# Attention and quantised linear layer on eight cores: fewer head pairs projected in place, half weights first, masks of two chunks on TensorE

### What does this kernel compute?

```python
Q, K, V = (split_heads(x @ w) for w in (qw, kw, vw))      # x: 4 x 2048 x 256, 16 heads of 16
score = einsum('bhqd,bhkd->bhqk', Q, K) / sqrt(256) - NEG * (1 - causal)
attn = einsum('bhqk,bhkd->bhqd', softmax(score), V)
x = layernorm(x + merge_heads(attn) @ ow)
xq, xs = mx_quantize(x)        # blocks of 32, nearest value of an FP6 grid
wq, ws = mx_quantize(weight)
x = layernorm(x + (xq * xs) @ (wq * ws).T + bias)
```

### What does the change do?

The first halves of the q and k weights are loaded ahead of everything else, the other halves after the inputs, and the edge mask is loaded and rounded later. Only head pairs 0 and 1, those of chunk 0, are lifted (six lifts instead of twelve); chunk 1 takes its queries and keys from the projection, and three projections, `("proj","q",0,0,0)` and `("proj","k",0,0,b)`, are new. The stacking transfers for these keys put only head pairs 2 and 3 in place. In chunks 1 and 2 the causal mask is added by TensorE, as a matmul of the identity with the edge after the two score matmuls of a diagonal piece, and VectorE reduces both halves at once. The model's constants are new, so the order changes.

```diff
 def pieces(n):
     qc = CHUNKS[n][1]
-    return [("piece", n, p, j, kc, min(CH, (2 * j + 2) * P - kc * CH))
-            for j in range(qc * BPC, (qc + 1) * BPC) for kc in range(j // 2 + 1) for p in range(PAIRS)]
+    turns = [(j, kc, p) for j in range(qc * BPC, (qc + 1) * BPC) for kc in range(j // 2 + 1) for p in range(PAIRS)]
+    if n == 0:
+        turns.sort(key=lambda turn: (turn[0] > 1, turn[2] if turn[0] < 2 else 0))
+    return [("piece", n, p, j, kc, min(CH, (2 * j + 2) * P - kc * CH)) for j, kc, p in turns]
...
-LOADED = {"k": (13000, 16700, 22500, 25700), "q": (7800, 29500), "v": 17400}
-QUEUE_FREE = 32000
+LOADED = {"k": (11000, 13500, 17300, 19800), "q": (8000, 22300), "v": 14800}
+QUEUE_FREE = 24500
...
-LIFT_LEAD, K_LEAD, Q_LEAD = 14515, 17211, 8702
+LIFT_LEAD, K_LEAD, Q_LEAD = 11212, 28547, 21543
...
-WAKE_FIRST, WAKE_LINEAR = 3, 3
+WAKE_FIRST, WAKE_LINEAR = 4, 3
...
-EARLIER, LATER = {"waiting": 851, "urgent": 300, "piece": 218, "score": 0, "pv": -100}, 145
-WAKE_TIME, WAKE_MARGIN, LATER_FRONT, SPACING = 215, 100, 0, 433
-MASKED = ()
-BEHIND, LEAD = 600, 4000
+EARLIER, LATER = {"waiting": 200, "urgent": 853, "piece": 166, "score": 1, "pv": -117}, 759
+WAKE_TIME, WAKE_MARGIN, LATER_FRONT, SPACING = 215, 100, -74, 0
+MASKED = (1, 2)
+BEHIND, LEAD = 553, 3574
...
-    jobs = [*lift("k", 1, 0, 1), *v(0), *lift("q", 0, 2), *lift("k", 0, 2), *lift("q", 0, 3), *lift("k", 0, 3),
-            *lift("k", 1, 2, 3), *v(1), *keys(0, 1), *asked(0, 1), *v(2), *v(3), *asked(1, 0), *keys(1, 0),
-            *asked(1, 1), *keys(1, 1)]
+    jobs = [*lift("k", 0, 1), *lift("k", 1, 0, 1), *asked(0, 0), *keys(0, 0), *v(0), *v(1), *keys(0, 1), *asked(0, 1), *v(2), *v(3),
+            *asked(1, 0), *keys(1, 0), *asked(1, 1), *keys(1, 1)]
...
-    first = [*lift("q", 0, 0, 1), *lift("k", 0, 0, 1)]
+    first = [*lift("q", 0, 0, 1), *lift("k", 0, 0)]
...
         def queries_ready(n, p):
-            return lifted("q", 0, n * PAIRS + p) if n < PAIRS else (queries_in[n], 2 * TERMS * LANDED)
+            return (queries_in[n], 2 * TERMS * LANDED) if n else lifted("q", 0, p)
         def keys_ready(g, p, kc):
             oc, d = divmod(g * PAIRS + p, OCP)
-            return lifted("k", kc, d) if oc == 0 and kc < 2 else (stacked[oc][kc], TERMS * LANDED)
+            return lifted("k", kc, d) if g == 0 and kc < 2 else (stacked[oc][kc], copies(oc, kc) * LANDED)
...
+            def half(t, src, oc):
+                return w[t][:, :, oc * P:(oc + 1) * P], by_block(src)[:, :, oc * P:(oc + 1) * P]
+            load(*half("q", qw, 0), q_in[0])
+            load(xqT[:, :, :CH], by_block(xq_t)[:, :, :CH], q_in[0])
             load(ident_raw, ident_d, ident_in)
+            load(*half("k", kw, 0), k_in[0])
+            load(*keys_of(0), k_in[0])
             load(edge_raw, edge_d[:, CH - 2 * P:], edge_in)
-            load(w["q"][:], by_block(qw), q_in[0])
-            load(xqT[:, :, :CH], by_block(xq_t)[:, :, :CH], q_in[0])
-            load(w["k"][:], by_block(kw), k_in[0])
-            load(*keys_of(0), k_in[0])
             load(*keys_of(1), k_in[1])
...
             load(cut[:], cut_d, cut_in)
+            load(*half("q", qw, 1), w_in["q"])
+            load(*half("k", kw, 1), w_in["k"])
...
+                    if oc + i == 0:
+                        for d in range(PAIRS, OCP):
+                            load(k_st[oc][rows, d, keys].bitcast(F32), parts[t][d:P:OCP, part].bitcast(F32), stacked[oc][kc])
+                    else:
+                        load(k_st[oc][rows, :, keys].bitcast(F32), parts[t][:, part].bitcast(F32), stacked[oc][kc])
```

More of the change, by code:

```diff
@@ L131 @@
 BANKS = 3
-def turn_of(oc, i):
-    return oc * QC + i
 def pieces(n):
     qc = CHUNKS[n][1]
-    return [("piece", n, p, j, kc, min(CH, (2 * j + 2) * P - kc * CH))
-            for j in range(qc * BPC, (qc + 1) * BPC) for kc in range(j // 2 + 1) for p in range(PAIRS)]
+    turns = [(j, kc, p) for j in range(qc * BPC, (qc + 1) * BPC) for kc in range(j // 2 + 1) for p in range(PAIRS)]
+    if n == 0:
+        turns.sort(key=lambda turn: (turn[0] > 1, turn[2] if turn[0] < 2 else 0))
+    return [("piece", n, p, j, kc, min(CH, (2 * j + 2) * P - kc * CH)) for j, kc, p in turns]
 PE_COLUMN, PAIR_OF_PASSES, PV_COLUMN, PV_FIXED, SWITCH = 0.4515, 858, 1.67, 20, 95
@@ L150 @@
 SIGNAL, BACK = 215, 160
-LOADED = {"k": (13000, 16700, 22500, 25700), "q": (7800, 29500), "v": 17400}
-QUEUE_FREE = 32000
-STACK_TIME, STAGE_TIME, QUERIES_TIME, LANDING = 6300, 1450, 3000, 2000
-LIFT_LEAD, K_LEAD, Q_LEAD = 14515, 17211, 8702
+LOADED = {"k": (11000, 13500, 17300, 19800), "q": (8000, 22300), "v": 14800}
+QUEUE_FREE = 24500
+STACK_TIME, STACK_HALF, STAGE_TIME, QUERIES_TIME, LANDING = 6300, 4000, 1450, 3000, 2000
+LIFT_LEAD, K_LEAD, Q_LEAD = 11212, 28547, 21543
 SHARED = ("shift", "sums", "turn_pair", "proj", "v")
@@ L249, in needs @@
         oc, d = divmod(g * PAIRS + p, OCP)
-        first = ("lift", "q", 0, d) if oc + qc == 0 else ("queries", n)
-        return first, ("lift", "k", kc, d) if oc == 0 and kc < 2 else ("stack", oc, kc)
+        first = ("lift", "q", 0, d) if n == 0 else ("queries", n)
+        return first, ("lift", "k", kc, d) if g == 0 and kc < 2 else ("stack", oc, kc)
     def piece_cost(item):
@@ L262, in gives @@
         return [("queries", n) for n, (g, qc) in enumerate(CHUNKS)
-                if n >= PAIRS and g // (NG // IC) == item[2] and qc == item[3]]
+                if n and g // (NG // IC) == item[2] and qc == item[3]]
     def due(item):
@@ L319, in do_job @@
             if t == "k":
-                landed[t] = done["stack", oc, 2 * i + b] = dma(low, STACK_TIME)
+                landed[t] = done["stack", oc, 2 * i + b] = dma(low, STACK_TIME if oc + i else STACK_HALF)
                 flat.append(("stack", *item[1:]))
@@ L329, in gives_chunks @@
     def gives_chunks(oc, i):
-        return [n for n, (g, qc) in enumerate(CHUNKS) if n >= PAIRS and g // (NG // IC) == oc and qc == i]
+        return [n for n, (g, qc) in enumerate(CHUNKS) if n and g // (NG // IC) == oc and qc == i]
     def ask(n):
@@ L337, in ask @@
             return
-        if any(("queries", m) not in flat for m in range(PAIRS, n)):
+        if any(("queries", m) not in flat for m in range(1, n)):
             return
@@ L343, in ask_all @@
     def ask_all():
-        for n in range(PAIRS, len(CHUNKS)):
+        for n in range(1, len(CHUNKS)):
             ask(n)
@@ L455, in plan @@
         do_job(0)
+    flat.append(("edge",))
     while s_next < NSTEP or pv_next < NSTEP:
@@ L539 @@
 LIFT_HIGHS = {item: sum(2 if e[1] == "q" else 1 for e in LIFTS[:k + 1]) for k, item in enumerate(LIFTS)}
+TURNS = {t: [item[2:] for item in ORDER if item[0] == "proj" and item[1] == t] for t in "qk"}
 STAGED = [item[1:] for item in ORDER if item[0] == "stage"]
@@ L611, in build @@
             sem(n) for n in ("v_in", "ident_in", "edge_in", "cut_in", "f_in", "bias_in", "late_in"))
+        w_in = {t: sem(f"w_{t}_in") for t in "qk"}
         filled = sem("filled")
@@ L702, in build, with copies @@
         w_tmp = [a[:, QB - IC:] for a in (quant, power, shifted)]
+        def copies(oc, kc):
+            return TERMS * (PAIRS if (oc, kc // 2) == (0, 0) else 1)
         def low_made(t, oc, i, b):
-            return low_ready[t], turn_of(oc, i) if t == "q" else 2 * (turn_of(oc, i) - 1) + b + 1
+            return low_ready[t], TURNS[t].index((oc, i, b)) + 1
         def parts_read(engine, t, oc, i, b):
+            oc, i, b = TURNS[t][TURNS[t].index((oc, i, b)) - 1]
             if t == "k":
-                turn, b = divmod(2 * turn_of(oc, i) + b - 1, 2)
-                oc, i = divmod(turn, QC)
-                engine.wait_ge(stacked[oc][2 * i + b], TERMS * LANDED)
+                engine.wait_ge(stacked[oc][2 * i + b], copies(oc, 2 * i + b) * LANDED)
             else:
-                oc, i = divmod(turn_of(oc, i) - 1, QC)
                 engine.wait_ge(q_stored, (STAGED.index((t, oc, i)) + 1) * LANDED)
@@ L774, in stack @@
                         sp.wait_ge(high_ready, HIGH_NUMBER[t, oc, i, b] + 1)
-                    load(k_st[oc][term * TERM_ROWS:(term + 1) * TERM_ROWS, :, kc * CH:(kc + 1) * CH].bitcast(F32),
-                         parts[t][:, part].bitcast(F32), stacked[oc][kc])
+                    rows, keys = slice(term * TERM_ROWS, (term + 1) * TERM_ROWS), slice(kc * CH, (kc + 1) * CH)
+                    if oc + i == 0:
[3 more added lines that the diff above has]
+                        load(k_st[oc][rows, :, keys].bitcast(F32), parts[t][:, part].bitcast(F32), stacked[oc][kc])
             def queries(n):
@@ L849, in proj @@
                     once(k_in[2 * i + b], 2 * LANDED if i + b == 0 else LANDED)
+                if oc:
+                    once(w_in[t], LANDED)
                 pe.wait_ge(*free_for(item))
@@ L1053, in _, with round_edge @@
             nc.scalar.activation(ident_r[:], ident_raw, ACT.Copy).then_inc(ident_set, 1)
-            act.wait_ge(edge_in, LANDED)
```

(8 more changed lines are left out.)

### What does the profiler show before the change?

One profiled execution on the slowest core, in us unless ns is written; L12 is line 12 of the kernel. 1 busy time (PEld: TensorE's weight loads), 2 busy tenths in 40 slices (PEclk: granted clock), 3 DMA queues, 4 the chain that ended last, 5 costly groups with the idle time before them and its releaser, 6 DMA issues. The chain is left out here.

```text
span 349.0 us, 5781 instructions; the slowest of 8 cores (342.3 to 349.0 us)
## 1 busy us (share of the span) xinstructions
PE 331.7 (95%) x2052; PEld 184.6 (53%) x2052; DVE 256.8 (74%) x525; ACT 190.1 (54%) x388; POOL 91.2 (26%) x123
## 2 busy tenths in 40 slices
PE   5799999999999999999999999999999998999784
PEld 2145377655564545545555454556554465675552
DVE  7352977798898889897778768776867179846764
ACT  2133333374375368664768775574876656756313
POOL 9700003234334110034240013331001413513432
PEclk9699999999999999999999999999999999999989
DMA  5940008475564660000116000000000000000001
GB/s 108 273 117 0 0 1 150 96 139 87 122 92 66 74 92 1 2 0 21 30 48 183 2 0 0 4 1 2 0 2 0 3 2 3 0 32 32 1 0 60
DMA packets 11004, 16.10 MB, mean 46 GB/s; under 512 B 1504, under 2 KB 5600, under 8 KB 10976
## 3 DMA queue, kind: packets, MB, share of 16 engines
q1 hardware_dynamic: 10976, 15.73, 22.0%
HBM read 8.26 MB, written 2.62 MB: 31 GB/s over the span
## 5 line engine op out<-in xcount | busy, mean ns | idle before, releaser
L1119 ACT ACTIVATE probs<-psum 128x512 f32<-128x512 f32 (+4 forms) x302 | 150.2, 558 | 79.3 <-PE psum L943 76.2
L1254 DVE TENSOR_REDUCE tops<-psum 128x2 f32<-128x1024 f32 x96 | 113.4, 1220 | 21.7 <-PE psum L911 21.1
L943 PE MATMUL psum<-q_st,k_st 128*128 128x512 f32 (+7 forms) x432 | 107.9, 347 | 0.0
L911 PE MATMUL psum<-k_st,q_st 126*128 126x512 f32 (+1 forms) x320 | 100.6, 404 | 1.1 <-DVE tops L1254 0.9
L943 PEld LDWEIGHTS psum<-q_st,k_st 128*128 128x128 f32 x432 | 67.4, 189 | 54.1 <-ACT probs L1119 35.9
L1392 POOL TENSOR_TENSOR probs<-probs,cut 128x256 uint32<-128x256 uint32 x64 | 47.9, 751 | 141.2 <-ACT probs L1119 141.1
L1249 DVE CUSTOM_DVE_ANT_0 psum<-psum,edge 128x256 f32<-128x256 f32 (+1 forms) x128 | 68.5, 583 | 16.3 <-PE psum L911 15.6
L964 PE MATMUL psum<-probs,v_st 128*17 128x512 f32 (+7 forms) x864 | 78.0, 440 | 1.5 <-POOL probs L1392 1.5
L911 PEld LDWEIGHTS psum<-k_st,q_st 126*128 126x128 f32 x320 | 53.6, 190 | 30.8 <-DVE tops L1254 12.4
L964 PEld LDWEIGHTS psum<-probs,v_st 128*17 128x17 f32 x864 | 15.2, 96 | 27.7 <-ACT probs L1119 11.8
L1371 POOL TENSOR_TENSOR parts_k<-w_fT,parts_k 128x512 fp32r<-128x512 f32 x6 | 7.7, 1281 | 54.8 <-ACT w_fT L1067 54.8
(11 more groups left out here) (84 smaller groups left out, 221.5 us busy)
## 6 DMA issues: line engine op xcount, KB each, us to landing
k_st<-parts_k SPq DMA_DIRECT2D x18, 256.0 KB, 5.6
q_st<-q_parts SPq DMA_DIRECT2D x36, 64.0 KB, 2.5
xT<-in_x_t SPq DMA_DIRECT2D x4, 512.0 KB, 10.9
q_parts<-parts_q SPq DMA_DIRECT2D x3, 512.0 KB, 5.6
xqT<-in_xq_t SPq DMA_DIRECT2D x2, 512.0 KB, 10.8
x_res<-in_x_own SPq DMA_DIRECT2D x1, 1024.0 KB, 6.9
out<-x_res SPq DMA_DIRECT2D x3, 256.0 KB, 2.1
w_q<-in_qw SPq DMA_DIRECT2D x1, 256.0 KB, 5.0
```

The costliest lines, as they stand in the source:

```text
L911: last = nc.tensor.matmul(slot(item)[:, half, :keys], q_st[:TOP_ROW, n % QBUFS, p, half, at:at + P], k[:TOP_ROW, pair, kc * CH:kc * CH + k ...
L943: last = nc.tensor.matmul(slot(use)[:, 0, at * cols:(at + 1) * cols], k[:, pair, kb * P:(kb + 1) * P], q_st[:, n % QBUFS, p, half, columns ...
L1119: nc.scalar.activation(probs[:, s % PROBS, h + 1 - n:h + 1, columns(s)], slot(use)[:, 0, :n * cols].rearrange("p (h q) -> p h q", h=n), AC ...
L1254: last = nc.vector.tensor_reduce(top, slot(item)[:, :, :keys], AX_X, ALU.max)
```

### How fast was the old version?

| | |
|---|---|
| time, median of 3 runs | 350.55 us (349.82 to 350.66) |
| profiled execution | 350.8 us, span 349.0 us (slowest of 8 cores, 342.3 to 349.0) |
| TensorE (PE) busy | 331.7 us (95%) |
| TensorE weight load (PEld) busy | 184.6 us (53%) |
| VectorE (DVE) busy | 256.8 us (74%) |
| ScalarE (ACT) busy | 190.1 us (54%) |
| GpSimd (POOL) busy | 91.2 us (26%) |
| input queue (q1) | 10976 packets, 15.73 MB, 22.0% of 16 engines' span |

### Faster or slower?

New time over old: 0.9853, so faster.

The changed kernel takes 345.12 us (median of 4 runs, 344.09 to 346.04), beside 350.23 us for the kernel before (4 runs). The ratio is 0.9853, with a 95% interval of 0.9819 to 0.9887: 1.5% faster, 5.1 us. Runs in which one die ran visibly slower than the other are left out of the ratios here.

The account below looks back on a forecast made before the run. Bound by TensorE's queue until the first scores, by TensorE and VectorE together from about 40 to 160 us. Start 3 to 5, TensorE 2.6, waits up to 2 us, minus DRAM trip and stacking: 350.55 - 7.5 = 343.0 us, range 338.5 to 347.5.

Parts of the forecast that it names:

- VectorE relief: VectorE loses 5.6 us of lifts and 8 us on masked pieces; TensorE's waits at 60 to 160 us shorten by up to 2 us.
- the first k lift waits for the queue and not for its load: At the start, q lifts and fourteen planned wake matmuls hold the first k lift until 18.84 us; it comes 3 to 5 us earlier.
- the q lifts begin 1 to 2 us earlier: At the start, loading half weights first should let the q lifts start 1 to 2 us earlier.
- the filling wake matmuls shrink: With a load modelled to land sooner, the filling wake matmuls should shrink; no size of its own.
- TensorE's net work falls by 2.6 us: On TensorE, six lifts go (11.7 us), three projections come (5.6 us), masks add 3.5 us: net 2.6 us less.
- the 3.5 us of the sum: Masks on TensorE add 512 columns to each of 16 pieces, 0.22 us each, 3.5 us in all.
- The way to the other side: In the front, chunk 1's first pieces wait, idling TensorE and VectorE 8 us or more; masks cost 3.5 us: 352.5 us; slower 0.09.

### Why was the prediction right in its time, and which terms were not?

The forecast was 343.0 us in a range of 338.5 to 347.5 us, and faster; measured were 345.12 us, 5.1 us less than before. The direction and the mechanism at the start were right, but the sum was shared out wrongly: 7.5 us had been forecast, from 3 to 5 us of start, 2.6 us of TensorE's work and up to 2 us of VectorE relief, as if these added up. Measured were 5.6 us for the start alone, 2.6 us for all the rest alone, and 5.1 us for both.

**The main cause is the start: alone it gives as much as the whole change.** (A lift is a projection for one pair of heads made directly in its place, first two for the queries, q, then those for the keys, k. Wake matmuls have no result in use and keep TensorE active; fillers are short ones planned between other work.) With only the loads, the edge and the wake matmuls of the change put into the kernel before, it took 344.68 us (ratio 0.9844, 0.9814 to 0.9873), against 345.12 us for all of the change (0.9853, 0.9819 to 0.9887). The other way round, the changed kernel with the start of before took 347.63 us (0.9926, 0.9900 to 0.9953): 2.5 us of the gain are lost, and 2.6 us are left that come from the other parts together. The time is that of the slowest of eight cores, and in the profiled execution before it was a core (core 4) whose q inputs had landed late: q lifts at 10.89 us instead of 7.5 us, 6.26 us long instead of 3.7 us, then 1.8 us of planned wake matmuls (as on every core), so that the first k lift stood at 18.84 us instead of 12.87 us. On all eight cores the first score then followed 49.9 to 50.3 us behind. The granted clock in the q lifts' stretch of that core (10.9 to 17.1 us) and after it, in the kernel before (columns: stretch, busy of PE, PEld, DVE, ACT, POOL, granted clock, DMA share, GB/s):

```profile
10.90:17.10 6.20, 6.20 (x25) 1.33 (x25) 1.10 (x2) 1.26 (x2) 4.74 (x1) 0.57 1.03 286
17.10:30.00 12.90, 12.90 (x83) 7.09 (x80) 5.38 (x11) 4.22 (x7) 0.00 (x0) 1.00 0.32 83
```

The mean of 0.57 is mostly the lower level, 1.2 GHz, after a wait of 4.36 us for the load; from 17.1 to 30 us the clock is at 2.4 GHz (1.00). The Trainium skill, "TensorE: Matmul & The Clock Gate", section "What's actually happening", says that the throttled state is the default and that activity lifts it. By that rule the lifts after a long wait start cold, and this trace agrees: 6.26 us cold against 3.66 us for as many matmuls warm. The wait alone does not decide it, though: after the change, core 2 waited 3.18 us and its q lifts took 3.66 us.

**The step that the first k lift waits for the queue and not for its load** was right. Its size was given as 3 to 5 us, and as a mean of the eight cores it was 4.2 us (16.3 to 12.0 us); on core 4 it was 7.4 us (18.84 to 11.40 us), on core 0, where nothing had been late, 2.05 us (12.87 to 10.82 us), nearly all of it the seven short wake matmuls. That the q lifts begin 1 to 2 us earlier came out at the low end (9.4 to 8.4 us as a mean). That the gain falls mostly on the late cores had not been seen: the page and the timeline of one core show the slowest of them, and 5.5 of the 6.7 us between the quickest and the slowest core were made there. That the filling wake matmuls shrink came true only ahead of the first k lift, where seven went; in all, the short ones before the first scores grew from ten to nineteen.

**The step that TensorE's net work falls by 2.6 us and comes off the time** failed on the metric. The removed work went as forecast: in busy time on core 7, lifts fell from 22.6 to 10.7 us and projections rose from 16.9 to 22.7 us. The masks were sized rightly too: they show as 6.4 us of busy time, but follow each other so closely that they take about 3.8 us (0.24 us a piece), beside the 3.5 us of the sum. But the new order has nineteen short wake matmuls (fillers) between 49 and 62 us. In that stretch pieces of chunks 1 and 2 come in a row and VectorE reduces one every 1.1 us. Without the fillers the kernel took 343.26 us (ratio 0.9807, 0.9775 to 0.9838); TensorE then waited 2.5 us for VectorE's reductions there, and the first score came at most 0.7 us earlier. So 2.5 us of TensorE's time in that stretch are waiting for VectorE, with or without fillers, about as much as the 2.6 us that the sum had counted. That the saving went into these waits is an inference; no run takes back the lifts or the projections alone. What stayed is that more work stands ahead of the first score, which leaves 274.6 us behind it instead of 280.3 us while the first score itself moves from 62.8 to 65.0 us (core 0); core 0 gains 3.5 us in all and core 7 2.5 us. But the kernel with only the start of the change has its first score at 61.7 us and its cores at 341.0 to 342.0 us, against 339.6 to 342.9 us here. The other parts thus lower the quickest core by 1.4 us. The slowest is not lower because its q inputs landed at 10.24 us in that execution, against 8.30 us at the latest in the one of the start alone: from its first k lift to its end it took 329.2 us, less than any core did with the start alone (329.6 to 331.6 us). How late the inputs land differs between executions, and three and four runs do not tell 344.68 from 345.12 us.

**VectorE's relief was mis-sized.** Forecast were 8 us from the masks and 5.6 us from the lifts. With the masks back on VectorE and nothing else changed, it was busy for 251.7 us instead of 249.4 us: 2.3 us for sixteen pieces, 0.14 us each and not 0.5 us. The mean of 720 ns of a masked reduction and the 141 ns of its read had been added, while the next one starts 0.65 us after it (0.38 us where it is only 256 columns wide, as in eight of the sixteen pieces). The kernel took 344.01 us so (0.9819, 0.9799 to 0.9839), no slower than with them on TensorE.

**The way to the other side**, that chunk 1's pieces idle for 8 us or more behind their projection and transfers, did not come true. TensorE was busy for 38.55 of the first 40 us on core 4, with projections and values put in between. VectorE had a wait of 6.5 us there (25.7 to 32.2 us), but before it had one of 5.5 us (27.9 to 33.4 us). Its 352.5 us does not follow from the terms named with it either: 343.0 and 8 us are 351.0 us, and the masks' 3.5 us were already in the sum.

The start has two halves. With the new loads alone, and the seven short wake matmuls kept, the kernel took 348.67 us (0.9960, 0.9930 to 0.9990), with the new wake matmuls alone 347.12 us (0.9922, 0.9894 to 0.9950). They bring 0.4% and 0.8%, and 1.6% together, because the slowest core counts: with either half some core still began its k lifts late (17.34 and 15.98 us in the profiled executions, against 19.20 us before), and only with both did all begin by 11.79 us. Some of this last figure is luck with the landing of the loads, as said above.

What stays open: why undoing the start in the changed kernel costs only 2.5 us, where one contribution seen is that loads landed earlier in its profiled execution; and which of the other parts (fewer lifts, the masks, the new constants and the order that follows from them) brings the 2.6 us that are left without the start. Of these, only the masks were taken back alone.

### What carries over to other kernels?

When the time is that of the slowest of several cores with one program, compare the same early instruction on all cores before pricing anything: a spread that is already there at 20 us and nearly constant from then on belongs to the loads and the clock at the start, not to the middle. In every case here in which the wake matmuls lasted until the first load had landed, the lifts behind them took 3.7 us; fixed wake matmuls behind the load only delayed. Gains that act on the slowest of several cores need not add up: measure them together and apart. Matmuls saved ahead of a stretch that another engine paces can turn into waits there; fillers that a plan puts into such a stretch are a sign of it beforehand.

### What did the runs show of the hardware that was not expected?

- The same loads on the same queue land at different times on the eight cores: the q inputs at 7.5 to 11.0 us before, at 7.15 to 10.24 us after.
- A wait of 2.63 us for the load left the q lifts partly cold on core 5 before (5.36 us), while on core 2 after, 3.18 us of waiting behind four long wake matmuls left them warm (3.66 us). With the same four, 1.97 us of waiting left them partly cold on one core of the kernel without fillers (5.36 us). The length of the wait alone does not tell.
- Two masked reductions cost VectorE only 0.14 us more per piece than one plain reduction over both halves, though each leaves a separate read of 0.14 us in the trace.
